# A filter network's arguments in turns, products on zeros in its pauses, and the filters of five units stored ahead of the rest

## The chip, the cores and the metric

The kernel runs on one core of a Trainium2 chip. The metric is the device time of one execution in microseconds; the median of several runs stands for a kernel. The profile shows one execution; its engines are PE (TensorE, matmuls; PEld is its weight load), DVE (VectorE), ACT (ScalarE), POOL (GpSimd) and SP (SyncE, which here issues the transfers; SPq is its sequencer).

## The reference

The input x is (4, 64, 256, 256) in float32. Layer 0 is a long two-dimensional convolution per channel, whose filter is the outer product of two one-dimensional filters of 256 taps, made by two small networks with sines:

```
def implicit_filter(z, w1, b1, w2, b2, w3, b3, wo, freq, t, deltas):
    h = sin(freq * (z @ w1 + b1))
    h = sin(freq * (h @ w2 + b2))
    h = sin(freq * (h @ w3 + b3))
    return (h @ wo) * exp(-t * abs(deltas))
hx, hy = implicit_filter(z, X...), implicit_filter(z, Y...)
k = transpose(einsum('ijk,imk->ijmk', hx, hy)[0], (2, 0, 1))
y = irfft2(rfft2(x, (512, 512)) * rfft2(k, (512, 512)) / 512)[..., :256, :256]
x = y + x * bias[:, None, None]
```

Layer 1 whitens the channels: the covariance of every ninth sample, five Newton-Schulz steps to its inverse square root, and one 64 x 64 matrix applied to all of x with the mean taken off.

## The kernel before

The convolution runs as two Toeplitz products per unit. A unit is one channel of two of the four images; there are 128 units (two sweeps of 64 channels), with the input x[q] as one transfer of 512 KB. `make_v(q)` multiplies x by the Toeplitz matrix of the one direction (f = 0), `make_y(q)` multiplies the result by that of the other (f = 1). TensorE takes them in the order v(0), v(1), y(0), v(2), y(1), v(3), and so on. Each product has two images and two halves; a half is four lines (667 to 670): three matmuls of 256 columns on high and low parts of the operands in the rounded type, and one plain float32 matmul of 128 columns, which runs as two passes. Line 782 is the matmul of the whitening at the end, in tiles of 1 MB (the transform).

The filters come first. The network for both directions runs as one 128-row network: line 654 is the first matmul, line 658 the other three; between them DVE makes the argument (lines 500 to 506: bias and frequency, the number of turns by adding and subtracting a large constant, three subtractions of parts of two pi, a clamp) and ACT takes the sine (line 451). In layer 0, DVE also makes the sampling mask (lines 509 to 513). DVE waits at line 496, and PE ahead of line 654, for all four parameter transfers. Line 520 multiplies by the decay and raises `filt_ready`.

SP stores the filters once (line 295, 128 rows of 1.5 KB), waits for it, and then loads for units 0 to 2 their Toeplitz source (`load_hankel`, line 262, two transfers of 128 KB, one a direction: 128 rows that each begin one element further). Then it stores fifteen more copies (line 301), waits for all of them, and from unit 3 on reads each sixteenth of the rows from another copy. Buffers: three for the filters as loaded, five for x, two for results. ACT flips and rounds the loaded filters (`flip`, lines 425 and 426), DVE takes the low part (`split_t`, line 534); ACT rounds x (`round_x`, line 435), POOL takes its low part (`split_x`, line 367). When a product v is done, ACT copies and rounds it (lines 442 and 444) and DVE splits it (line 525); when y is done, DVE adds bias times x (`finish_y`, line 545) into a result buffer once the earlier store out of it has landed (`y_stored`), and SP stores it (`store_y`, line 272).

All transfers are issued by SP in program order, and a wait holds what stands behind it. Its loop is

```
for q in range(UNITS):
    load_x(q + 4)
    store_y(q - 1)
    load_hankel(q + 5)
    load_kept(q)
```

DVE's loop has per unit `split_v(q)`, `finish_y(q - 1)`, `split_t(q + 2)` and the sum of the masked samples of unit q - 2; ACT's has `round_v(q)`, `round_x(q + 2)`, `flip(q + 2)`.

Of the kernel before, what the change touches and what calls it, by code (L numbers as in the profile page):

```python
# [6 lines left out]
F32 = mybir.dt.float32  # L7
F32R = mybir.dt.float32r
I32 = mybir.dt.int32
ALU = mybir.AluOpType  # L10
# [14 lines left out]

COPIES = 16
COPY_PITCH = 2 * C * GLEN + 1024 + 128
MAGIC = 1.5 * 2.0 ** 23
TWO_PI = 2 * math.pi
PI_HI = 6.28125  # L30
PI_MID = math.floor((TWO_PI - PI_HI) * 2.0 ** 21) / 2.0 ** 21
PI_LO = TWO_PI - PI_HI - PI_MID
PI_BELOW = 3.1415925
# [33 lines left out]
def conv_whiten(nc, x, first, hidden, columns, bias, out):  # L67
    g_dram = nc.dram_tensor("filters", [COPIES, COPY_PITCH], F32, kind="Internal").ap()
    y_dram = nc.dram_tensor("convolved", [SWEEPS * P, ROWS * XW], F32, kind="Internal").ap()

    with ExitStack() as ctx:
        def sb(name, shape, dt=F32):
            return ctx.enter_context(nc.sbuf_tensor(name, shape, dt))

        def sem(name):
            return ctx.enter_context(nc.semaphore(name))
# [45 lines left out]
        small = sb("small", [P, 8])  # L122
        col = sb("col", [P, 4])
        chan_i, chan, rate = sb("chan_i", [P, 1], I32), sb("chan", [P, 1]), sb("rate", [P, 1])


        arg, turns, hid, pos_f, pos, decay = (kept[:, k * S:(k + 1) * S] for k in range(6))
        pos_i = pos_f.bitcast(I32)
# [41 lines left out]

        params_loaded, bias_loaded, w_zeroed = sem("params_loaded"), sem("bias_loaded"), sem("w_zeroed")
        pool_step, ident_ready = sem("pool_step"), sem("ident_ready")
# [3 lines left out]
        decay_ready, filt_ready, filt_stored = sem("decay_ready"), sem("filt_ready"), sem("filt_stored")  # L176
        copies_stored = sem("copies_stored")
        x_loaded = [sem(f"x_loaded{k}") for k in range(X_SLOTS)]
        hankel_loaded = [sem(f"hankel_loaded{k}") for k in range(H_SLOTS)]
# [46 lines left out]
        last_y, last_x = LAST % 2, LAST % X_SLOTS  # L226

        block = ctx.enter_context(nc.Block())

        @block.sync  # L230
        def _(sp):
            sp.dma_start(first_sb, first).then_inc(params_loaded, 16)
            sp.dma_start(col[:], columns).then_inc(params_loaded, 16)

            sp.wait_ge(w_zeroed, 1)
            for k in range(2):
                h = slice(k * ORDER, (k + 1) * ORDER)
                sp.dma_start(w_sb[h, :, h], hidden[h, :].rearrange("p (l n) -> p l n", l=3)
                             ).then_inc(params_loaded, 16)

# [7 lines left out]
            def load_hankel(q):  # L248
                if q >= UNITS:
                    return  # L250
                k = q % H_SLOTS

                wait(sp, flipped, q - H_SLOTS + 1)
                wait(sp, t_lo_done, q - H_SLOTS + 1)
                for f in range(2):
                    at = (f * C + q % C) * GLEN
                    if q < H_SLOTS:
                        src = bass.AP(tensor=g_dram.tensor, offset=at, ap=[[1, P], [1, S]])
                    else:
                        src = bass.AP(tensor=g_dram.tensor, offset=at,  # L260
                                      ap=[[COPY_PITCH + P // COPIES, COPIES], [1, P // COPIES], [1, S]])
                    sp.dma_start(hankel[k][:, f, :], src).then_inc(hankel_loaded[k], 16)  # L262
# [89 lines left out]
        def _(pool):  # L352
# [8 lines left out]
            def split_x(q):  # L361
                if q >= UNITS:
# [54 lines left out]
        def _(act):  # L417
            def flip(q):
                if q >= UNITS:
                    return  # L420
                k, h = q % T_SLOTS, q % H_SLOTS
                act.wait_ge(hankel_loaded[h], 32 * (q // H_SLOTS + 1))
# [58 lines left out]
        def _(dve):  # L481
# [13 lines left out]
            nc.vector.tensor_scalar(rate[:], rate[:], 1.0 / (S - 1), None, ALU.mult).then_inc(rate_ready, 1)  # L495
            dve.wait_ge(params_loaded, 16 * 4)
            for layer in range(3):

                dve.wait_ge(f_mm, layer + 1)
                chained(nc.vector.tensor_scalar(arg, ps[:, 0, 0:S], col[:, layer:layer + 1], col[:, 3:4],  # L500
                                                ALU.add, ALU.mult))
                chained(nc.vector.tensor_scalar(turns, arg, 1.0 / TWO_PI, MAGIC, ALU.mult, ALU.add))
                chained(nc.vector.tensor_scalar(turns, turns, MAGIC, None, ALU.subtract))
                for part in (PI_HI, PI_MID, PI_LO):
                    chained(nc.vector.scalar_tensor_tensor(arg, turns, -part, arg, ALU.mult, ALU.add))  # L505
                nc.vector.tensor_scalar(arg, arg, PI_BELOW, -PI_BELOW, ALU.min, ALU.max).then_inc(f_dve, 1)
                if layer == 0:
                    dve.wait_ge(index_ready, 1)
                    chained(nc.vector.tensor_copy(idx, index.bitcast(I32)))
                    chained(nc.vector.tensor_scalar(near, idx, 1.0 / STRIDE, MAGIC, ALU.mult, ALU.add))  # L510
                    chained(nc.vector.tensor_scalar(near, near, MAGIC, float(STRIDE), ALU.subtract, ALU.mult))
                    chained(nc.vector.tensor_tensor(idx, idx, near, ALU.subtract))
                    nc.vector.tensor_scalar(mask[:], idx, 0.0, None, ALU.is_equal).then_inc(mask_ready, 1)
                dve.wait_ge(f_sin, layer + 1)
            dve.wait_ge(decay_ready, 1)

            chained(nc.vector.tensor_scalar(decay[0:C, :], decay[0:C, :], 1.0 / (2 * S), None, ALU.mult))
            dve.wait_ge(filt_zeroed, 1)
            dve.wait_ge(f_mm, 4)
            nc.vector.tensor_tensor(filt[:, 0:S], ps[:, 0, 0:S], decay, ALU.mult).then_inc(filt_ready, 1)  # L520

            def split_v(q):
# [31 lines left out]

            split_t(0)
            split_t(1)
# [94 lines left out]
        def _(pe):  # L651
            mm = nc.tensor.matmul
            pe.wait_ge(params_loaded, 16 * 4)
            mm(ps[:, 0, 0:S], first_sb[:, 0:2 * ORDER], first_sb[:, 2 * ORDER:], start=True, stop=True
               ).then_inc(f_mm, 1)
            for layer in range(3):
                pe.wait_ge(f_sin, layer + 1)
                mm(ps[:, 0, 0:S], w_sb[:, layer, :], hid, start=True, stop=True).then_inc(f_mm, 1)

            pe.wait_ge(filt_ready, 1)  # L660

# [12 lines left out]
            def make_v(q):  # L674
# [3 lines left out]
                pe.wait_ge(x_lo_done, q + 1)  # L678
                pe.wait_ge(t_lo_done, q + 1)

# [135 lines left out]
```

## Time and profile before

| | us |
|---|---|
| median of 3 runs (lowest, highest) | 929.42 (927.54, 931.83) |
| the profiled execution: time | 929.32 |
| the profiled execution: span, first to last instruction | 927.3 |
| TensorE busy (share of the span) | 854.4 (92%) |
| VectorE busy | 578.9 (62%) |
| GpSimd busy | 494.4 (53%) |
| ScalarE busy | 400.7 (43%) |

Busy time says how long an engine had an instruction in work, not what it was worth: matmuls are pipelined, and their ends are modelled. The engines' shares are averages over the filters at the start, the convolution, the whitening matrix and its transform, so a single stage is to be read by its own stretch of the span.

### The profile page before, as it was taken

The numbers are of one execution on the slowest core, as the hardware profiler recorded it, in microseconds if no ns is written. First come the engines' busy times: TensorE is split into PE (matmuls) and PEld (weight loads), VectorE is DVE, ScalarE is ACT, GpSimd is POOL, SyncE is SP. The second block draws the span as 40 slices with busy tenths as digits, with TensorE's granted clock in tenths as the row PEclk, the third lists the DMA queues.
The fourth block names the chain that finished last, engine by engine and source line by source line (L and its number), as shares of the span: only waits on it lengthen the run. The fifth ranks groups of instructions, "written<-read, shape, count | busy, mean of one in ns | idle before, by whom it ended". The sixth has DMA issues, their size and how long they took to land.

```text
span 927.3 us, 16068 instructions
## 1 busy us (share of the span) xinstructions
PE 854.4 (92%) x6202; PEld 717.6 (77%) x6202; DVE 578.9 (62%) x640; ACT 400.7 (43%) x716; POOL 494.4 (53%) x278
## 2 busy tenths in 40 slices
PE   2799999999999999999999999998999999877773
PEld 0799999999999999999999999998544444323221
DVE  5398888888888866877768887876333333322221
ACT  2355555555555535555455555551233333222220
POOL 2298888888888866777768877873000000000000
PEclk9999999999999999999999999999999999999997
DMA  3799989989988886999999999997999999999998
GB/s 107 235 319 290 281 288 283 287 286 285 283 284 289 283 279 209 354 344 314 323 321 341 359 342 324 329 325 264 408 394 428 425 427 427 427 427 427 427 428 345
DMA packets 99351, 306.39 MB, mean 330 GB/s; under 512 B 13483, under 2 KB 48332, under 8 KB 84684
## 3 DMA queue, kind: packets, MB, share of 16 engines
q1 hardware_dynamic: 99276, 305.37, 92.4%
q8 instruction: 49, 0.80, 0.3%
q14 instruction: 26, 0.21, 0.1%
HBM read 167.96 MB, written 137.36 MB: 329 GB/s over the span
## 4 chain that ended last, share of the span: by engine, by line
PE 73%; DMA 17%; DVE 3%; SPq 3%; issue 1%; ACT 1%; DVEq 0%; ACTq 0%
PE ps L670 21%; PE ps L782 15%; PE ps L667 12%; PE ps L668 11%; PE ps L669 11%; DMA arena<-convolved 11%; DMA convolved<-arena 4%; PE ps L702 2%; DMA arena<-x 1%; SPq L262 1%; DVE arena L545 1%; SPq L272 1%; SPq L318 1%; DVE arena L505 1%; PE ps L722 0%
## 5 line engine op out<-in xcount | busy, mean ns | idle before, releaser
L670 PE MATMUL ps<-arena 128*128 128x128 f32 x2048 | 394.1, 274 | 0.0
L667 PE MATMUL ps<-rounded 128*128 128x256 f32 x1024 | 373.9, 365 | 10.8 <-DVE rounded L534 8.7
L401 POOL TENSOR_TENSOR arena<-arena,mask 128x1024 f32<-128x1024 f32 x126 | 326.1, 2588 | 68.0 <-DVE arena L545 67.7
L670 PEld LDWEIGHTS ps<-arena 128*128 128x128 f32 x2048 | 315.7, 190 | 0.0
L669 PE MATMUL ps<-rounded 128*128 128x256 f32 x1024 | 288.5, 282 | 0.0
L668 PE MATMUL ps<-rounded 128*128 128x256 f32 x1024 | 288.2, 281 | 0.0
L782 PE MATMUL ps<-arena 128*128 128x512 f32 x488 | 216.3, 597 | 27.9 <-DMA arena<-convolved 27.8
L545 DVE SCALAR_TENSOR_TENSOR arena<-arena,bias_sb,ps 128x1024 f32<-128x1024 f32 x127 | 162.5, 1280 | 91.9 <-DMA convolved<-arena 47.7
L782 PEld LDWEIGHTS ps<-arena 128*128 128x128 f32 x488 | 90.7, 190 | 152.5 <-issue 104.5
L667 PEld LDWEIGHTS ps<-rounded 128*128 128x128 f32 x1024 | 197.0, 192 | 12.1 <-issue 12.0
L367 POOL TENSOR_TENSOR rounded<-arena,rounded 128x512 fp32r<-128x512 f32 x128 | 165.3, 1291 | 72.3 <-ACT rounded L435 70.8
L668 PEld LDWEIGHTS ps<-rounded 128*128 128x128 f32 x1024 | 197.4, 193 | 0.0
L669 PEld LDWEIGHTS ps<-rounded 128*128 128x128 f32 x1024 | 193.1, 189 | 0.0
L647 DVE TENSOR_SCALAR arena<-ps,small 128x1024 f32<-128x1024 f32 x64 | 82.1, 1283 | 173.1 <-PE ps L782 173.1
L553 DVE TENSOR_REDUCE arena<-arena 128x116 f32<-128x1044 f32 x126 | 155.5, 1234 | 0.0
L477 ACT ACTIVATE arena<-ps,small 128x1024 f32<-128x1024 f32 x64 | 71.3, 1114 | 191.2 <-PE ps L782 191.2
L442 ACT COPY arena<-ps 128x512 f32<-128x512 f32 x128 | 75.1, 587 | 161.0 <-PE ps L670 161.0
L525 DVE TENSOR_TENSOR rounded<-ps,rounded 128x512 fp32r<-128x512 f32 x128 | 88.0, 688 | 31.6 <-ACT rounded L444 31.5
L435 ACT CAST rounded<-arena 128x512 fp32r<-128x512 f32 x128 | 80.4, 628 | 54.8 <-DMA arena<-x 54.8
L534 DVE TENSOR_TENSOR rounded<-arena,rounded 128x512 fp32r<-128x512 f32 x128 | 91.8, 717 | 11.5 <-ACT rounded L426 11.5
L425 ACT COPY arena<-arena 128x256 f32<-128x256 f32 x128 | 51.8, 405 | 76.7 <-PE ps L670 66.1
L426 ACT CAST rounded<-arena 128x512 fp32r<-128x512 f32 x128 | 78.9, 617 | 0.0
(93 smaller groups left out, 194.3 us busy)
## 6 DMA issues: line engine op xcount, KB each, us to landing
arena<-x SPq DMA_DIRECT2D x128, 512.0 KB, 5.5
convolved<-arena SPq DMA_DIRECT2D x256, 256.0 KB, 5.4
out<-arena SPq DMA_DIRECT2D x64, 1024.0 KB, 14.6
arena<-convolved SPq DMA_DIRECT2D x47, 1024.0 KB, 18.9
arena<-filters SPq DMA_DIRECT2D x256, 128.0 KB, 4.7
arena<-convolved SPq DMA_DIRECT2D x28, 512.0 KB, 6.2
filters<-arena SPq DMA_DIRECT2D x16, 192.0 KB, 3.5
rounded<-convolved SPq DMA_DIRECT2D x3, 1024.0 KB, 10.7
```

The costliest lines, as they stand in the source:

```text
L367: nc.gpsimd.tensor_tensor(x_lo[k], row_block(q % X_SLOTS, 0), x_hi[k].bitcast(F32), ALU.subtract).then_inc(x_lo_done, 1)
L401: nc.gpsimd.tensor_tensor(masked_of(k, 0, PER), by_image(y_sb[k]), mask_of(q // C, 0, PER), ALU.mult).then_inc(masked_done, 1)
L525: nc.vector.tensor_tensor(v_lo[k], ps_v[k][:, :, 0:S], v_hi[k].bitcast(F32), ALU.subtract).then_inc(v_lo_done, 1)
L534: nc.vector.tensor_tensor(t_lo[k], hankel[h][:, :, ::-1], t_hi[k].bitcast(F32), ALU.subtract).then_inc(t_lo_done, 1)
L545: nc.vector.scalar_tensor_tensor(y_sb[k], x_sb[q % X_SLOTS], bias_sb[:, q % C:q % C + 1], ps_y[k].rearrange("p a n -> p (a n)"), ALU.mult, ...
L553: nc.vector.tensor_reduce(z_of(q % C), grouped(q % 2, 0, BLOCKS), AX_X, ALU.add).then_inc(z_done, 1)
L647: nc.vector.tensor_scalar(places[out_at[t]][:, TW // 2:TW], src, small[:, 6:7], None, ALU.add).then_inc(t_dve, 1)
L667: mm(wide, hi[:, b, cols], t_hi[k][:, f, :], start=True, stop=False)
L668: mm(wide, hi[:, b, cols], t_lo[k][:, f, :], start=False, stop=False)
L669: mm(wide, lo[:, b, cols], t_hi[k][:, f, :], start=False, stop=False)
L670: last = mm(o[:, b, m * S + P:(m + 1) * S], block1[:, b, cols], t_f32[k][:, f, :], start=False, stop=True)
L782: last = mm(ps[:, bank(t, u) + r, :], dmat, places[k][:, w:w + IMG], start=True, stop=True)
```

## The change

In the network, the argument is made in turns: frequency is divided by two pi once (a fifth column of `col`), DVE adds bias and multiplies, rounds to the nearest whole number by adding a large constant, and one operation gives minus the fraction of a turn; ACT's sine multiplies by minus two times a little less than pi. The factor on the decay is taken ahead of the layers, the mask behind `filt_ready`. The parameter transfers get semaphores of their own, and the first matmul waits for its own only. TensorE gets products on a zeroed tile in pauses (`warm_up`): two ahead of the first matmul, two or three behind each layer's, fifteen behind the last.

The filters of units 0 to 4 (`AHEAD`) go to a DRAM tensor of their own, in one store a direction that writes all sixteen copies of five rows, one issued by SP and one by ACT; units 0 to 4 read from there, all from spread copies. Behind the loads of units 0 to 4 (with x(4) pulled ahead of unit 3's), SP stores all filters in four transfers of four copies each, and waits for them ahead of unit 5's load. For unit 0, the flip, the split and TensorE's waits go by direction. `round_x(0)` moves behind ACT's store, `round_x(1)` behind unit 0's flips.

```diff
         def _(sp):
-            sp.dma_start(first_sb, first).then_inc(params_loaded, 16)
-            sp.dma_start(col[:], columns).then_inc(params_loaded, 16)
+            sp.dma_start(first_sb, first).then_inc(first_loaded, 16)
+            sp.dma_start(col[:, 0:4], columns).then_inc(columns_loaded, 16)
...
+        def copies_of(dram, k, n, row, rows):
+            return bass.AP(tensor=dram.tensor, offset=k * COPY_PITCH + row * GLEN,
+                           ap=[[GLEN, rows], [COPY_PITCH, n], [1, GLEN]])
+
+        def store_filters(eng, f):
+            eng.wait_ge(filt_ready, 1)
+            eng.dma_start(copies_of(first_dram, 0, COPIES, f * C, AHEAD),
+                          filt[f * C:f * C + AHEAD, :].unsqueeze(1).to_broadcast([AHEAD, COPIES, GLEN])
+                          ).then_inc(first_stored[f], 16)
...
-            sp.wait_ge(filt_ready, 1)
-            sp.dma_start(bass.AP(tensor=g_dram.tensor, offset=0, ap=[[GLEN, 2 * C], [1, GLEN]]), filt
-                         ).then_inc(filt_stored, 16)
-            sp.wait_ge(filt_stored, 16)
-            for q in range(H_SLOTS):
+            store_filters(sp, 0)
+            for q in range(AHEAD):
+                if q == H_SLOTS:
+                    load_x(AHEAD - 1)
                 load_hankel(q)
-            for k in range(1, COPIES):
-                sp.dma_start(bass.AP(tensor=g_dram.tensor, offset=k * COPY_PITCH, ap=[[GLEN, 2 * C], [1, GLEN]]), filt
-                             ).then_inc(copies_stored, 16)
-            sp.wait_ge(copies_stored, 16 * (COPIES - 1))
-            for q in range(H_SLOTS, 5):
-                load_hankel(q)
-
+            for k in range(0, COPIES, COPIES // 4):
+                sp.dma_start(copies_of(g_dram, k, COPIES // 4, 0, 2 * C),
+                             filt.unsqueeze(1).to_broadcast([P, COPIES // 4, GLEN])).then_inc(filt_stored, 16)
             for q in range(UNITS):
-                load_x(q + 4)
+                if q > 0:
+                    load_x(q + 4)
                 store_y(q - 1)
+                if q == 0:
+                    sp.wait_ge(filt_stored, 16 * 4)
                 load_hankel(q + 5)
...
+            nc.gpsimd.memset(idle, 0.0).then_inc(idle_ready, 1)
             nc.gpsimd.memset(w_sb, 0.0).then_inc(w_zeroed, 1)
...
-            round_x(0)
             for layer in range(3):
                 act.wait_ge(f_dve, layer + 1)
-                nc.scalar.activation(hid, arg, ACT.Sin).then_inc(f_sin, 1)
+                nc.scalar.activation(hid, rest, ACT.Sin, scale=-2.0 * PI_BELOW).then_inc(f_sin, 1)
+            store_filters(act, 1)
+            round_x(0)
+
+            for f in range(2):
+                act.wait_ge(first_hankel[f], 16)
+                nc.scalar.copy(t_hi[0][:, f, :], hankel[0][:, f, ::-1]).then_inc(first_hi, 1)
+                flat = nc.scalar.copy(t_f32[0][:, f, :], hankel[0][:, f, :P - 1:-1])
+                flat.then_inc(flipped if f else first_flat, 1)
             round_x(1)
-            flip(0)
             flip(1)
...
-                chained(nc.vector.tensor_scalar(arg, ps[:, 0, 0:S], col[:, layer:layer + 1], col[:, 3:4],
+                chained(nc.vector.tensor_scalar(arg, ps[:, 0, 0:S], col[:, layer:layer + 1], col[:, 4:5],
                                                 ALU.add, ALU.mult))
-                chained(nc.vector.tensor_scalar(turns, arg, 1.0 / TWO_PI, MAGIC, ALU.mult, ALU.add))
-                chained(nc.vector.tensor_scalar(turns, turns, MAGIC, None, ALU.subtract))
-                for part in (PI_HI, PI_MID, PI_LO):
-                    chained(nc.vector.scalar_tensor_tensor(arg, turns, -part, arg, ALU.mult, ALU.add))
-                nc.vector.tensor_scalar(arg, arg, PI_BELOW, -PI_BELOW, ALU.min, ALU.max).then_inc(f_dve, 1)
-                if layer == 0:
...
+                chained(nc.vector.tensor_scalar(near_int, arg, MAGIC, None, ALU.add))
+                nc.vector.scalar_tensor_tensor(rest, near_int, MAGIC, arg, ALU.subtract, ALU.subtract
+                                               ).then_inc(f_dve, 1)
...
-            split_t(0)
+            for f in range(2):
+                dve.wait_ge(first_hi, f + 1)
+                split = nc.vector.tensor_tensor(t_lo[0][:, f, :], hankel[0][:, f, ::-1],
+                                                t_hi[0][:, f, :].bitcast(F32), ALU.subtract)
+                split.then_inc(t_lo_done if f else first_lo, 1)
             split_t(1)
...
-            pe.wait_ge(params_loaded, 16 * 4)
+            def warm_up(n):
+
+                for _ in range(n):
+                    mm(ps[:, 5, 0:S], idle[:, 0:P], idle, start=True, stop=True)
+
+            pe.wait_ge(idle_ready, 1)
+            warm_up(2)
+            pe.wait_ge(first_loaded, 16)
             mm(ps[:, 0, 0:S], first_sb[:, 0:2 * ORDER], first_sb[:, 2 * ORDER:], start=True, stop=True
                ).then_inc(f_mm, 1)
             for layer in range(3):
+                warm_up(2 if layer == 0 else 3)
+                if layer == 0:
+                    pe.wait_ge(hidden_loaded, 16 * 2)
                 pe.wait_ge(f_sin, layer + 1)
                 mm(ps[:, 0, 0:S], w_sb[:, layer, :], hid, start=True, stop=True).then_inc(f_mm, 1)
 
+            warm_up(15)
             pe.wait_ge(filt_ready, 1)
...
                 pe.wait_ge(x_lo_done, q + 1)
-                pe.wait_ge(t_lo_done, q + 1)
+                if q == 0:
+                    pe.wait_ge(first_flat, 1)
+                    pe.wait_ge(first_lo, 1)
+                else:
+                    pe.wait_ge(t_lo_done, q + 1)
...
                 pe.wait_ge(v_lo_done, q + 1)
+                if q == 0:
+                    pe.wait_ge(flipped, 1)
+                    pe.wait_ge(t_lo_done, 1)
```

## Rows read from the trace of the kernel before

**Rows 1.** The page: the span, and PE's busy tenths in 40 equal slices.

```profile
span 927.3 us, 16068 instructions
...
PE   2799999999999999999999999998999999877773
```

**Rows 2.** Stages: window and length, busy time (count) by engine, clock, DMA share, GB/s.

```profile
29.55:35.20 5.65, 5.62 (x26) 5.65 (x27) 0.69 (x1) 1.71 (x5) 0.00 (x0) 1.00 1.07 396
...
40.00:53.20 13.20, 13.20 (x116) 13.20 (x116) 10.47 (x10) 7.40 (x15) 9.37 (x6) 1.00 0.95 290
...
100.00:300.00 200.00, 200.00 (x1737) 200.00 (x1736) 161.81 (x175) 108.89 (x216) 174.24 (x88) 1.00 0.91 286
```

**Rows 3.** The chain that ended last, in order of time: start us, us, what.

```profile
2.36 2.12 DMA arena<-hidden
...
16.29 0.55 DVE arena L500
...
21.05 0.44 DVE arena L520
21.50 1.87 DMA filters<-arena
...
23.75 4.01 DMA arena<-filters
...
30.55 0.43 PE ps L670 x2
```

**Rows 4.** Instructions in order of time, 0 to 22 us: start us, us, what.

```profile
0.73 0.42 POOL L370 MEMSET arena<- 128x384 f32 x1 [0.29 <-POOLq L807]
0.74 0.43 SPq L232 DMA_DIRECT2D arena<-first  x1
...
2.81 0.51 ACT L447 ACTIVATE arena<-arena,rate 128x256 f32<-128x256 f32 x1 [0.80 <-DVE rate L495]
...
11.55 0.54 DVE L500 TENSOR_SCALAR arena<-ps,col 128x256 f32<-128x256 f32 x1
12.12 0.29 DVE L502 TENSOR_SCALAR arena<-arena 128x256 f32<-128x256 f32 x1
...
12.78 1.34 DVE L505 SCALAR_TENSOR_TENSOR arena<-arena 128x256 f32<-128x256 f32 x3
...
14.48 0.42 ACT L451 ACTIVATE arena<-arena 128x256 f32<-128x256 f32 x1 [4.32 <-DVE arena L506]
...
14.95 1.22 PE L658 MATMUL ps<-arena 128*128 128x256 f32 x2 [3.52 <-ACT arena L451]
```

**Rows 5.** PE alone in order of time, 28 to 37 us.

```profile
30.35 0.63 PE L670 MATMUL ps<-arena 128*128 128x128 f32 x2
...
31.42 0.63 PE L670 MATMUL ps<-arena 128*128 128x128 f32 x2
...
35.45 0.28 PE L669 MATMUL ps<-rounded 128*128 128x256 f32 x1
```

**Rows 6.** Transfers: issues, KB each, median us to landing; extremes; GB/s over 23:30.

```profile
arena<-filters SPq DMA_DIRECT2D x1, 128.0 KB, 2.6
...
filters<-arena SPq DMA_DIRECT2D x16, 192.0 KB, 3.5
...
convolved<-arena SPq DMA_DIRECT2D x2, 256.0 KB, 5.3
...
DMA to landing us min/median/max: 1.9/4.6/7.5
...
GB/s 0 0 0 0 0 0 0 35 99 105 82 88 70 94 99 105 117 94 100 94 88 100 217 269 328 263 158 117 217 310 316 304 222 263 357 375 395 419 395 395
```

**Rows 7.** SP's issues in order of time, 20 to 75 us.

```profile
37.60 2.50 SPq L262 DMA_DIRECT2D arena<-filters  x4
```

**Rows 8.** The transform: PE's waits (us, times, longest), and line 782's durations (ns).

```profile
PE ps L782 <- DMA arena<-convolved: 27.8, 23, 1.3
...
L782 PE MATMUL ps<-arena x488: 592/592/697, 658.6 to 912.3; 128*128 128x512 f32 x163
```

More of the change, by code:

```diff
@@ L26 @@
 COPIES = 16
+AHEAD = 5
 COPY_PITCH = 2 * C * GLEN + 1024 + 128
@@ L29 @@
 TWO_PI = 2 * math.pi
-PI_HI = 6.28125
-PI_MID = math.floor((TWO_PI - PI_HI) * 2.0 ** 21) / 2.0 ** 21
-PI_LO = TWO_PI - PI_HI - PI_MID
 PI_BELOW = 3.1415925
@@ L68, in conv_whiten @@
     g_dram = nc.dram_tensor("filters", [COPIES, COPY_PITCH], F32, kind="Internal").ap()
+    first_dram = nc.dram_tensor("first_filters", [COPIES, COPY_PITCH], F32, kind="Internal").ap()
     y_dram = nc.dram_tensor("convolved", [SWEEPS * P, ROWS * XW], F32, kind="Internal").ap()
@@ L122, in conv_whiten @@
         small = sb("small", [P, 8])
-        col = sb("col", [P, 4])
+        col = sb("col", [P, 5])
         chan_i, chan, rate = sb("chan_i", [P, 1], I32), sb("chan", [P, 1]), sb("rate", [P, 1])
-        arg, turns, hid, pos_f, pos, decay = (kept[:, k * S:(k + 1) * S] for k in range(6))
+        arg, near_int, hid, pos_f, pos, decay = (kept[:, k * S:(k + 1) * S] for k in range(6))
+        rest = kept[:, 14 * S + MASK_COLS:15 * S + MASK_COLS]
+        idle = y_all[:, 0:S]
         pos_i = pos_f.bitcast(I32)
@@ L169, in conv_whiten @@
         ps_y = [ps[:, 4 + 2 * k:6 + 2 * k, :] for k in range(2)]
-        params_loaded, bias_loaded, w_zeroed = sem("params_loaded"), sem("bias_loaded"), sem("w_zeroed")
+        first_loaded, columns_loaded, hidden_loaded = sem("first_loaded"), sem("columns_loaded"), sem("hidden_loaded")
+        bias_loaded, w_zeroed, idle_ready = sem("bias_loaded"), sem("w_zeroed"), sem("idle_ready")
+        first_stored = [sem(f"first_stored{f}") for f in range(2)]
+        first_hankel = [sem(f"first_hankel{f}") for f in range(2)]
+        first_hi, first_flat, first_lo = sem("first_hi"), sem("first_flat"), sem("first_lo")
         pool_step, ident_ready = sem("pool_step"), sem("ident_ready")
@@ L177, in conv_whiten @@
         copies_stored = sem("copies_stored")
+        turns_ready = sem("turns_ready")
         x_loaded = [sem(f"x_loaded{k}") for k in range(X_SLOTS)]
@@ L238, in _ @@
                 sp.dma_start(w_sb[h, :, h], hidden[h, :].rearrange("p (l n) -> p l n", l=3)
-                             ).then_inc(params_loaded, 16)
+                             ).then_inc(hidden_loaded, 16)
             def load_x(q):
@@ L256, in load_hankel @@
                     at = (f * C + q % C) * GLEN
[L257 to L261, printed above, removed]
+                    spread = [[COPY_PITCH + P // COPIES, COPIES], [1, P // COPIES], [1, S]]
+                    if q < AHEAD:
+                        sp.wait_ge(first_stored[f], 16)
+                        src = bass.AP(tensor=first_dram.tensor, offset=at, ap=spread)
+                        sp.dma_start(hankel[k][:, f, :], src
+                                     ).then_inc(hankel_loaded[k] if q else first_hankel[f], 16)
+                        continue
+                    src = bass.AP(tensor=g_dram.tensor, offset=at, ap=spread)
                     sp.dma_start(hankel[k][:, f, :], src).then_inc(hankel_loaded[k], 16)
@@ L421, in flip @@
                 k, h = q % T_SLOTS, q % H_SLOTS
-                act.wait_ge(hankel_loaded[h], 32 * (q // H_SLOTS + 1))
+                act.wait_ge(hankel_loaded[h], 32 * (q // H_SLOTS + (1 if h else 0)))
                 wait(act, y_mm, q - T_SLOTS + 1)
@@ L495, in _ @@
             nc.vector.tensor_scalar(rate[:], rate[:], 1.0 / (S - 1), None, ALU.mult).then_inc(rate_ready, 1)
-            dve.wait_ge(params_loaded, 16 * 4)
+            dve.wait_ge(columns_loaded, 16)
+            nc.vector.tensor_scalar(col[:, 4:5], col[:, 3:4], 1.0 / TWO_PI, None, ALU.mult).then_inc(turns_ready, 1)
+            dve.wait_ge(decay_ready, 1)
+            nc.vector.tensor_scalar(decay[0:C, :], decay[0:C, :], 1.0 / (2 * S), None, ALU.mult).then_inc(turns_ready, 1)
+            dve.wait_ge(turns_ready, 2)
@@ L504, in _ @@
-                for part in (PI_HI, PI_MID, PI_LO):
-                    chained(nc.vector.scalar_tensor_tensor(arg, turns, -part, arg, ALU.mult, ALU.add))
-                nc.vector.tensor_scalar(arg, arg, PI_BELOW, -PI_BELOW, ALU.min, ALU.max).then_inc(f_dve, 1)
-                if layer == 0:
[L508 to L513, printed above, removed]
+                chained(nc.vector.tensor_scalar(near_int, arg, MAGIC, None, ALU.add))
@@ L520, in _ @@
             nc.vector.tensor_tensor(filt[:, 0:S], ps[:, 0, 0:S], decay, ALU.mult).then_inc(filt_ready, 1)
+            dve.wait_ge(index_ready, 1)
+            chained(nc.vector.tensor_copy(idx, index.bitcast(I32)))
+            chained(nc.vector.tensor_scalar(near, idx, 1.0 / STRIDE, MAGIC, ALU.mult, ALU.add))
+            chained(nc.vector.tensor_scalar(near, near, MAGIC, float(STRIDE), ALU.subtract, ALU.mult))
+            chained(nc.vector.tensor_tensor(idx, idx, near, ALU.subtract))
+            nc.vector.tensor_scalar(mask[:], idx, 0.0, None, ALU.is_equal).then_inc(mask_ready, 1)
             def split_v(q):
```

2 lines of the change are left out of this document (removed).

## The prediction

> **What bounds the kernel now.** I read the page first: its slices say whether one engine fills the span [rows 1]. TensorE is at nine tenths from the third slice to the transform at the end, and at two and seven tenths in the first two, so the loss that an early change can touch is the prologue. Then the stages [rows 2]: in 100:300 TensorE is busy 200.00 of 200.00 us, with 1737 matmuls; a unit has 40 (two products, two images, two halves, five passes), so it takes 200/(1737/40) = 4.61 us and one of its two products 2.30 us. In 40:53.2 it has no gap either. So whatever moves the first products moves the end, if what feeds them keeps up; the transform that follows starts when the last product ends and moves along.
>
> Third, the chain in order of time for the first 30 us [rows 3]: the parameters land at 4.48, a layer of the filter network takes 4.74 us (DVE starts it at 11.55 and the next at 16.29 [rows 3, 4]), the filters are ready at 21.49, stored in 1.87 us, read back in 4.01 us, flipped and split, and the first product starts at 29.58.
>
> Fourth, that first product: the line 670 pair of one half starts at 30.35 and of the next at 31.42, 1.07 us apart; in 100:300 a half takes 2.30/4 = 0.576. At 35.45 stands one of the first short matmuls, 0.28 us [rows 5]. Those up to about 35.2 thus ran at 1.2 GHz and later ones at 2.4, though the granted-clock column reads 1.00 in both stretches [rows 2]; I go by the spacing. The rise came after about 5.6 us of unbroken products, and cost half of that, 2.8 us. A start at 29.58 at half speed equals one at 32.4 at full speed. In front of the first product of unit 5 (call it V5) stand nine products (V0 V1 Y0 V2 Y1 V3 Y2 V4 Y3), 9 x 2.305 = 20.75 us: V5 starts at 53.1 now. I compare the two kernels at V5.
>
> **The change, part by part.**
>
> *The first matmul* no longer waits for all parameters. The landing of the first transfer isn't shown; the last parameter transfer took 2.12 us from its issue [rows 3], so one issued at 0.74 [rows 4] lands at 2.86. Above, it can't be later than 4.48, when all had landed. I take 2.9, as it is the same kind of transfer. The two products on zeros ahead start at about 1.1 (a memset of 256 columns, 0.42 x 256/384 = 0.28 us [rows 4], ahead of the others) and take 0.86 each at half speed: a line 670 pair of 128 columns takes 0.43 there, so one of 256 columns twice that [rows 3]. They end at 2.8, just in time. Matmul to DVE is 1.34 (14.95 to 16.29): DVE starts layer 0 at 4.24, not 1.34 behind the 4.53 or so of now.
>
> The memset pushes GpSimd's chain by 0.28: the exponential (0.51 at 2.81) ends near 3.6, and the scaling of the decay, moved ahead of the layers (0.3 us), near 3.9; this is hidden until 4.24. The sine's table load goes ahead of its wait, beside DVE's first layer. If this cover failed, the cost is tenths.
>
> *A layer* before: DVE 2.93, ACT 0.47, TensorE 1.34. After: bias and frequency 0.57, rounding 0.33, one two-input operation 0.46 (a third of 1.34 with its gap), ACT 0.47, TensorE 1.34: 3.17 us [rows 3, 4]. With TensorE at full speed its pair takes 0.43 less: 2.74. The zero products (three between layers, 0.86 or 0.43 each) are done before the sine, or 0.24 late at half speed. Work on TensorE begins at 1.1, and 5.6 us of it raised the clock before, so I take one slow layer and two fast: 3.17 + 2.74 + 2.74 = 8.65, and 0.44 for the last multiply. Filters ready: F = 4.24 + 8.65 + 0.44 = 13.3, bound above by 14.7 (all slow, with the 0.24 twice). I use 13.4, against 21.49.
>
> *The mask's five DVE operations* (under 2 us) move from the shadow of layer 0's matmul to just behind F, where DVE would idle until the first filters are back at F+4.5. Hidden: the mask is first used after the first result.
>
> *Rounding of x(0)* moves behind ACT's wait for F and the store that it issues. With the split on GpSimd it is done by about F+2.5, and V0 comes later. Behind ACT's wait stands nothing sooner.
>
> *Store and read back.* Before, 1.87 us for all 128 rows in one copy, and 4.01 for both halves of unit 0's filters, read from that one copy; from the spread copies into an empty queue at 37.6 a half took 2.6 [rows 3, 6, 7]. After: sixteen copies of five rows, 123 KB for each direction, on two queues. Not shown; below, 1.87 (0.2 MB); above, 3.5, the median of the copies with a full queue. I take 1.87, as the queue is empty. The read is like the one of 2.6. V0 then needs only the x direction: half a rounding and half a split, 0.9 us with gaps. V0 can start at F + 0.05 + 1.87 + 2.6 + 0.9 = F+5.4.
>
> *Fifteen zero products* stand ahead of V0 on TensorE. They start about F-0.9 and take 6.45 at full speed: until F+5.5. So V0 starts at F+5.5 = 18.9, at full speed. If nothing were late after, V5 would start at 18.9 + 20.75 = 39.65, and 13.4 us are gained.
>
> *What is late next: the four transfers of all filters.* Before, the fifteen copies had landed when SP went on at 37.6 [rows 7], 15.5 us ahead of V5. Now SP first issues the filters of units 0 to 4; those of unit 4 wait for unit 1's split. Unit 1's filters land at F + 1.9 + 3 x 0.63 (issues, 2.50/4) + 2.6 = F+6.4, flip and split bring F+8.3 (V1 wants that at F+7.8; hidden by what follows), two issues F+9.5. Then 4 x 786 KB = 3.15 MB. In 29.55:35.20, when the fifteen copies went, DMA moved 396 GB/s [rows 2]: 8.0 us, with 1.3 to the first byte, 0.6 of reads ahead and 0.6 at the end. So SP's wait ends at S = F+20. Behind it are queued unit 5's filters, x(5), the store of result 0, and all of later units. Result 0's store is issued at S+1.9 (1.25 for two filter issues, 0.6 for x) and its second half lands 0.57 + 5.3 later [rows 6]: S+7.7. Finishing result 2 writes the same buffer, so DVE waits there, and the split of unit 5's filters stands behind it on DVE: 1.28 + 0.8 gives S+9.8 = F+29.8. TensorE waits for that split: V5 at 43.3, 3.6 us later than it could. After it a unit needs about 4 us of SP and DMA time against TensorE's 4.61, so the lag isn't paid twice. The store's latency is bound below by 3.5 us (the copies) and above by 7.5 (the longest of the filter transfers) [rows 6]: V5 1.8 sooner or 2.2 later. If the four went at 290 GB/s, the rate of 40:53.2 [rows 2], it were 2.9 later. I take 396, because nothing else is queued.
>
> **Sum.** V5 53.1 to 43.3: 9.8 us. The profiled execution took 929.32 us (span 927.3 and 2.0 outside it); the median of the runs is 929.42, the same. 929.32 - 9.8 = 919.5.
>
> **Rivals.**
> - *No stall* (915.9): if S came before F+16.4, the 13.4 us stay whole. For it: stores of results held TensorE nowhere in 40:53.2 [rows 2]. Against: 3.15 MB must pass one SP wait.
> - *Five rows, five engines* (920.9): if each first store used five of sixteen DMA engines, both the same, 246 KB would pass at 5/16 of 396 GB/s in 2.0 us, not 0.6, and with receipts all after F is about 1.4 later. For it: only the first stores have few rows; no row here shows such a shape. The Trainium skill (DMA: Bandwidth & Descriptors, "Why a DMA increments its semaphore by 16 and not by 1") says a transfer is split over the largest count up to 16 that divides the slower dimension of both sides, always the lowest-numbered engines; here that is five. By that rule the time would be 920.9; no run yet shows it.
> - *Clock falls again in the stall* (922.3): 3.6 us of idle ahead of V5, then 5.6 us at half speed once more, 2.8 us. For it: the first rise took that. Against: after the transform's 23 waits, none over 1.3 us, no matmul of its line took near double (592 ns, at most 697) [rows 8]. The Trainium skill (TensorE: Matmul & The Clock Gate, "Loop structure matters more than you think") says a wait for a DMA between products brings the half rate back; by that it would be 922.3.
> - *Zeros don't raise the clock*, the change not doing what it says (926.4): F is 14.7, fifteen products take 12.9, V0 starts at 26.7 at half speed, only 2.9 us sooner. Against: TensorE is as occupied by zeros. No row shows either.
> - *Slower* (943.8): the four transfers read each row of the filters four times over. If they ran at some 97 GB/s, the rate of the reads from the single copy from 24.6 us on [rows 6], they would take 32.4 us, V5 would be 24.4 later than forecast: 14.6 us lost. They decide for slower by 0.5% (4.65 us) from 8.0 + 9.8 + 4.65 = 22.4 us, or 140 GB/s. Against: stores of the same rows went at 396.
>
> **How the numbers follow.** Chances: forecast 0.51, no stall 0.17, five engines 0.12, clock falls 0.10, zeros 0.06, slow transfers 0.04. About 0.5% is what this kernel's measurement tells from no change; the first four are faster by more (0.90), zeros within it, slow transfers beyond it. The forecast's own bounds are 917.7 to 922.4. The range, 915.3 to 923.5, takes in the first four and F at its upper bound.
>
> **What would show it.** Three DVE operations a layer and 2.7 to 3.2 us; filters ready near 13.4; V0 near 18.9 at the short spacing; four filter transfers issued near 23 and landed near 33; DVE's finish of result 2 waiting for the result store, and TensorE 2 to 5 us idle ahead of V5 near 43, then none. Wrong if the first products keep the 1.07 spacing, if the four transfers take over 12 us, or if no wait stands at V5.

## The result, and the profile after

The changed kernel takes 925.18 us (median of 20 runs, 920.21 to 933.28) against 929.23 for the kernel before beside it: ratio 0.9951, 95% interval 0.9927 to 0.9975. That is 4 us gained where 9.8 were forecast; 925.18 lies above the range's end of 923.5. The profiled execution has a span of 922.9 us. Medians and ratios in this document are of fast executions; two slow ones, of 934.56 us (without zeros) and of 1081.13 us (one transfer a unit, at a granted clock of 0.75), are left out.

The page's slices of the changed kernel, TensorE and its clock:

```profile
PE   8989999999999999999999999998999999877773
...
PEclk9989999999999999999999999999999999999997
```

Against [rows 1], the two low slices at the start are gone; the first and the third now stand at eight tenths, and the clock's third slice too. Where the start went, in order of time (start us, us, what, idle before and its releaser):

```profile
5.80 0.42 ACT L471 ACTIVATE arena<-arena 128x256 f32<-128x256 f32 x1 [0.94 <-DVE arena L535]
...
9.03 0.42 ACT L471 ACTIVATE arena<-arena 128x256 f32<-128x256 f32 x1 [2.81 <-DVE arena L535]
...
11.83 0.42 ACT L471 ACTIVATE arena<-arena 128x256 f32<-128x256 f32 x1 [2.38 <-DVE arena L535]
...
13.13 0.42 DVE L540 TENSOR_TENSOR arena<-ps,arena 128x256 f32<-128x256 f32 x1 [1.34 <-PE ps L699]
...
13.59 0.29 SPq L241 DMA_DIRECT2D first_filters<-arena  x1
13.59 0.53 ACTq L241 DMA_DIRECT2D first_filters<-arena  x1
...
18.79 3.79 SPq L278 DMA_DIRECT2D arena<-first_filters  x6
21.29 0.40 ACT L477 CAST rounded<-arena 128x256 fp32r<-128x256 f32 x1 [6.51 <-DMA arena<-first_filters]
...
22.30 0.36 PE L710 MATMUL ps<-rounded 128*128 128x256 f32 x1 [2.82 <-DVE rounded L584]
```

The sines are 3.23 and 2.80 apart (4.74 a layer before [rows 3, 4]) and the filters are ready at 13.55: the network did what was forecast. Then the two first stores, issued at 13.59, let SP go on only at 18.79: 5.2 us, against 1.87 in [rows 3]. The read takes 2.5. TensorE had ended its zero products at 19.47 and waited 2.82 us for V0.

TensorE alone, from V0 to V5, the first product of unit 5 (the sixth unit):

```profile
23.07 0.28 PE L711 MATMUL ps<-rounded 128*128 128x256 f32 x1
23.19 0.35 PE L712 MATMUL ps<-rounded 128*128 128x256 f32 x1
...
23.63 0.56 PE L710 MATMUL ps<-rounded 128*128 128x256 f32 x1
...
26.74 0.36 PE L710 MATMUL ps<-rounded 128*128 128x256 f32 x1
...
44.48 0.38 PE L713 MATMUL ps<-arena 128*128 128x128 f32 x2
49.85 0.55 PE L710 MATMUL ps<-rounded 128*128 128x256 f32 x1 [4.99 <-issue]
...
54.03 0.36 PE L710 MATMUL ps<-rounded 128*128 128x256 f32 x1
```

V0 begins at full speed, its matmuls double from 23.3 to 26.7, and V5 (49.85) comes after 5.0 us of idle, at half speed until 53.9. Why V5 waits is on SP's queue and on DVE:

```profile
26.57 4.17 SPq L321 DMA_DIRECT2D filters<-arena  x4
38.64 1.17 SPq L282 DMA_DIRECT2D arena<-filters  x2
39.85 0.60 SPq L263 DMA_DIRECT2D arena<-x  x1
40.49 1.13 SPq L292 DMA_DIRECT2D convolved<-arena  x2
```

```profile
35.67 1.28 DVE L572 SCALAR_TENSOR_TENSOR arena<-arena,bias_sb,ps 128x1024 f32<-128x1024 f32 x1 [0.51 <-PE ps L713]
...
47.87 1.28 DVE L572 SCALAR_TENSOR_TENSOR arena<-arena,bias_sb,ps 128x1024 f32<-128x1024 f32 x1 [8.09 <-DMA convolved<-arena]
49.06 0.69 DVE L561 TENSOR_TENSOR rounded<-arena,rounded 128x512 fp32r<-128x512 f32 x1
```

What DMA moved over 26:39 (GB/s in 40 slices):

```profile
GB/s 353 293 158 243 177 306 333 380 367 427 388 350 367 336 397 369 388 388 317 383 383 383 369 378 373 374 359 383 378 369 383 293 76 38 28 24 24 19 0 0
```

SP issues the four transfers at 26.57 and waits for them until 38.64; the stream of some 370 GB/s ends near 36.4, and a thin tail and the landing take the last 2.2 us. Only then does SP take unit 5's filters, x(5) and the store of result 0, which lands 7.4 us after its issue. DVE stands 8.09 us ahead of the finish of result 2, with the split of unit 5's filters behind it (49.06), and TensorE behind that.

A handy mark for the start as a whole is the time at which DVE begins its finish of result 6 (the kernel before, then this one):

```profile
67.29 1.28 DVE L545 SCALAR_TENSOR_TENSOR arena<-arena,bias_sb,ps 128x1024 f32<-128x1024 f32 x1 [0.61 <-PE ps L670]
...
65.95 1.28 DVE L572 SCALAR_TENSOR_TENSOR arena<-arena,bias_sb,ps 128x1024 f32<-128x1024 f32 x1 [0.61 <-PE ps L713]
```

Up to 150 us TensorE has no gap behind it in either profile, so this execution gained 1.3 us at the start. The other 3 us of its span it gained later. They can't be laid to the change: from the finish of result 20 to the end, where the kernels do the same work, the fourteen profiles of this document take from 791.7 to 798.3 us. A second profile of the changed kernel (below) has the mark at 62.93. Below, the mark stands beside the time.

### The profile page after: what moved, and what is told of

Read it like the earlier page. It is cut to its first block, busy times and chain, and to the rows that moved or that the text cites. A ratio compares the mean times of both kernels' runs of the same rounds, so it can differ in the third digit from the quotient of the medians.

```text
span 922.9 us, 16153 instructions
## 1 busy us (share of the span) xinstructions
PE 867.1 (94%) x6252; PEld 728.6 (79%) x6252; DVE 572.5 (62%) x630; ACT 401.2 (43%) x718; POOL 494.9 (54%) x279
## 4 chain that ended last, share of the span: by engine, by line
PE 82%; DMA 12%; issue 2%; DVE 1%; POOL 0%; ACT 0%; SPq 0%; DVEq 0%; POOLq 0%
PE ps L713 24%; PE ps L832 16%; PE ps L710 13%; PE ps L711 13%; PE ps L712 13%; DMA arena<-convolved 11%; PE ps L752 2%; PE ps L687 1%; DMA first_filters<-arena 1%; PE ps L772 0%; ACT arena L504 0%; POOL arena L421 0%; DVE arena L678 0%; DMA arena<-first_filters 0%; DVE arena L572 0%
## 5 line engine op out<-in xcount | busy, mean ns | idle before, releaser
L561 DVE TENSOR_TENSOR rounded<-arena,rounded 128x512 fp32r<-128x512 f32 x127 | 89.7, 706 | 1.9 <-ACT rounded L447 1.9
```

What stands on the lines that cost most here:

```text
L561: nc.vector.tensor_tensor(t_lo[k], hankel[h][:, :, ::-1], t_hi[k].bitcast(F32), ALU.subtract).then_inc(t_lo_done, 1)
```

## The experiments

Ratios are to the kernel before, in runs on the same chip (930.32 us beside *SP's wait later*, *Sixteen rows*, *The network alone* and *The storage alone*; 931.15 beside *Four copies*, *Both mended*, *Longer zeros* and *No zeros*; 930.92 beside the last four).

**SP's wait later.** The wait moves behind the store of result 0.

```diff
                 store_y(q - 1)
-                if q == 0:
+                if q == 1:
                     sp.wait_ge(filt_stored, 16 * 4)
-                load_hankel(q + 5)
+                    load_hankel(5)
+                if q > 0:
+                    load_hankel(q + 5)
```

> Edit: SP waits for the four filter transfers, and issues unit 5's filters, only behind x(5) and the store of result 0. Theory (SP's wait holds the store of result 0, and with it DVE and TensorE): DVE's 8.1 us wait ahead of the finish of result 2 falls under 1 us, the 5.0 us gap of TensorE ahead of V5 falls under 1 us, the clock doesn't fall a second time, the finish of result 6 comes near 59 instead of 65.95, and the time is about 7 us below the changed kernel, near 918. Rival (the DMA engines are full with the four transfers, whatever the order): the gap stays over 3 us and the time near 925.

921.37 us, ratio 0.9900 (0.9865 to 0.9934). Store 0 is issued at 33.08 and DVE's finish of result 2 now waits 1.70 us:

```profile
33.08 2.68 SPq L292 DMA_DIRECT2D convolved<-arena  x2
38.97 2.47 SPq L282 DMA_DIRECT2D arena<-filters  x4
```

```profile
41.80 1.28 DVE L574 SCALAR_TENSOR_TENSOR arena<-arena,bias_sb,ps 128x1024 f32<-128x1024 f32 x1 [1.70 <-DMA convolved<-arena]
```

V5 comes at 46.19 after a gap of 1.01 us, without a second fall of the clock; result 6 is at 61.01, 4.9 us sooner than in the changed kernel's first profile (7 were expected; that unit 5's filters, still behind the wait, are the next to be late is argued) and 1.9 sooner than in its second. The stall goes with the place of the wait.

**Sixteen rows.** The first stores write sixteen rows a direction.

```diff
-            eng.dma_start(copies_of(first_dram, 0, COPIES, f * C, AHEAD),
-                          filt[f * C:f * C + AHEAD, :].unsqueeze(1).to_broadcast([AHEAD, COPIES, GLEN])
+            eng.dma_start(copies_of(first_dram, 0, COPIES, f * C, ROWS_AHEAD),
+                          filt[f * C:f * C + ROWS_AHEAD, :].unsqueeze(1).to_broadcast([ROWS_AHEAD, COPIES, GLEN])
```

> Edit: the first stores write sixteen rows a direction instead of five. Theory (five rows use five of the sixteen DMA engines, as the DMA share of 0.2 to 0.3 says): three times the bytes land sooner, in 2 to 3 us instead of 5.2; SP's wait ends near 36 instead of 38.6, V5 comes 2 to 3 us sooner, time about 2.5 us below the changed kernel, near 922.5. Rival (the cost is one of reading few partitions many times, or of sixteen writes a row): 5 us or more, up to 16 us, and the time is the same or longer.

925.89 us, 0.9959 (0.9936 to 0.9983); result 6 at 64.24. My theory missed: 3.2 times the bytes land in 5.3 and 5.5 us, not in 2 to 3, and the time is that of the changed kernel. That is the rival's forecast, at the lower end of its 5 to 16 us. Transfers of the changed kernel in 13.4:19, then of this one in 13:19 (busy share of the 16 DMA engines in 40 slices, in tenths; packets; landing):

```profile
DMA  0000000142232223323332222323222222210000
...
DMA packets 170, 0.25 MB, mean 44 GB/s; under 512 B 10, under 2 KB 170, under 8 KB 170
```

```profile
DMA  0000000038887998999999999999999897952000
...
DMA packets 544, 0.79 MB, mean 131 GB/s; under 512 B 32, under 2 KB 544, under 8 KB 544
...
first_filters<-arena SPq DMA_DIRECT2D x1, 384.0 KB, 5.3
first_filters<-arena ACTq DMA_DIRECT2D x1, 384.0 KB, 5.5
```

The busy share is two to three tenths with five rows and nine with sixteen. Beside the rows of 1.5 KB (160 and 512 packets) stand 10 and 32 small ones, 5 and 16 a store: five engines worked, then sixteen. In both an engine had sixteen packets a store, 32 in all: one row, sixteen times. So the landing may go by the packets of one engine, whatever the bytes and the number of engines, and the next run tests that.

**Four copies.** Four copies of sixteen rows: 4 packets an engine and store, 8 in all, as many as in the one copy before.

```diff
+FIRST_ROWS, FIRST_COPIES = 16, 4
...
+            eng.dma_start(copies_of(first_dram, 0, FIRST_COPIES, f * C, FIRST_ROWS),
...
+                        turns_of = [[FIRST_COPIES, P // FIRST_COPIES], [COPY_PITCH + 1, FIRST_COPIES], [1, S]]
+                        src = bass.AP(tensor=first_dram.tensor, offset=at, ap=turns_of)
```

> Edit: the first stores write four copies of sixteen rows (98 KB less than a third of the sixteen-row run's bytes a direction), and units 0 to 4 read row p from copy p modulo 4. Theory (a store's landing goes by the packets that one DMA engine gets: 8 in 1.87 us before, 32 in 5.2 and 5.3 us with five and with sixteen rows): 4 packets an engine and direction, 8 in all, land in 1.9 to 2.2 us; V0 near 19.5; the four transfers and V5 about 3.2 us sooner, the gap ahead of V5 as long or longer, finish of result 6 near 62.7 instead of 65.95; time near 922. Rival (a store of few partitions is slow whatever its packets): 4 us or more, time as the changed kernel.

922.55 us, 0.9921 (0.9895 to 0.9948).

```profile
first_filters<-arena SPq DMA_DIRECT2D x1, 96.0 KB, 2.4
first_filters<-arena ACTq DMA_DIRECT2D x1, 96.0 KB, 2.6
```

Fewer packets an engine land sooner (1.9 to 2.2 us were expected). As an engine has one row a store in all three runs, the number of its packets is also how often it reads that one row; which of the two sets the price was not tried apart. V0 starts at 19.91, 0.6 us behind the zero products, and result 6 is at 61.16, 4.8 us sooner than in the changed kernel's first profile. The gap ahead of V5 is still 3.9 us, as SP's wait is where it was. By mark and time this mend and the moved wait are worth about the same.

**The network alone**, with the storage of before:

> The network with arguments in turns and the products on zeros, with the storage, the reads and the splits of before. Theory (the network's part gives its gain in full, and the storage loses it): filters ready near 13.6, V0 8.1 us later near 21.6, no gap ahead of V5, so 8 us gained, and up to 10.7 where the clock stays up: 919 to 921.5. Rival (any earlier start is given back downstream): near 925, with a gap ahead of one of the first units.

922.88 us, 0.9930 (0.9903 to 0.9957), result 6 at 60.01: 7.3 us of the 8 forecast at the mark, and a time above the theory's 921.5. V0 follows its zero products after 2.2 us, at full speed, and stays there:

```profile
21.52 0.35 PE L692 MATMUL ps<-rounded 128*128 128x256 f32 x1 [2.20 <-DVE rounded L547]
...
35.78 0.36 PE L692 MATMUL ps<-rounded 128*128 128x256 f32 x1 [2.50 <-issue]
```

A gap of 2.5 us comes at unit 3, whose filters now wait for the fifteen copies (SP goes on at 30.67): the theory had no gap, the rival had one here, and what the clock won is given back there.

**The storage alone**, with the network of before and no zero products:

> The storage of the change (stores of five rows, four transfers, SP's wait ahead of unit 5) with the network of before and no products on zeros. Theory (storage costs): filters ready at 21.5, V0 near 30.2, SP's wait ends near 46.6, V5 near 57.8 and slow, against 53.1 before: 5 to 7 us lost, 934 to 936. Rival (storage gains by itself, as it is there to do): 929 or less.

934.66 us, 1.0042 (1.0016 to 1.0068), slower than before. SP's wait ends at 47.00 and V5 comes at 56.52 after a gap of 3.01 us, at full speed where slow was expected:

```profile
56.52 0.35 PE L694 MATMUL ps<-rounded 128*128 128x256 f32 x1 [3.01 <-issue]
```

Result 6 is at 72.50, 5.2 us later than before. By these two runs the network wins 7 us and the storage loses 4 to 5. On top of the new network the loss shows at the mark (60.01 for the network alone against 65.95 and 62.93) but not in the times: 0.9930 stands beside the changed kernel's 0.9951 and, in a second set of runs, 0.9929.

**Both mended.** Four copies of sixteen rows, and the wait behind the store of result 0.

> Four copies of sixteen rows, and SP's wait behind the store of result 0. Theory: both losses go, V0 near 19.5 without a fall of the clock behind the zeros, no gap over 1 us ahead of V5, finish of result 6 near 57.5 to 58 (67.29 before), about 12 us below the kernel before: 917 to 918, faster than both kernels. Rival (the DMA engines are then full and hold unit 5's filters): gap of 2 us or more ahead of V5, 920 or more.

919.33 us, 0.9884 (0.9850 to 0.9918), below both kernels, and 11.8 us below the kernel before beside it (about 12 were expected). Result 6 is at 57.55, as the theory had it; the gap ahead of V5 of 1.47 us lies between the theory's 1 and the rival's 2, and the median between 918 and 920. So the theory holds for the most part, with a remainder that the run without the wait looks into.

**Longer zeros.** The wait moved as in the first run, and `warm_up(22)` for `warm_up(15)`.

> SP's wait behind the store of result 0, and 22 zero products instead of 15 behind the last layer, so that they reach V0. Theory (TensorE's idle 3 us ahead of V0 let the clock fall at 23.4): no half-speed products from V0 on; V1 to V4 about 1.5 us sooner than in the run with the wait alone, of which the end keeps 0 to 1.5, as unit 5's filters are then late: 920 to 921.4. Rival (the fall comes from the switch of operands, not from the idle time): half-speed products from about 23.4 again.

924.39 us, 0.9940 (0.9912 to 0.9968). In the profile the theory holds: the zero products reach V0 at 22.23, no matmul up to V5 runs at half speed, result 0 is at 30.07 instead of 31.38 and result 6 at 59.82 instead of 61.01. The time doesn't show that 1.2 us: its interval overlaps that of the first run, and the median is higher. What it won in the runs is unclear.

**No zeros.** The changed kernel without any product on zeros.

> The changed kernel without any product on zeros. Theory (the zeros raise the clock, but what they win is taken back by the wait ahead of V5, which goes by the filters' time): layers of 3.2 us, filters ready near 14.3 instead of 13.55, V0 near 23.1 and slow for 5 to 6 us, V5 0.8 us later than with them, time 0 to 1.5 us above the changed kernel. Rival (the zeros are what gains): 3 us or more above it, 928 to 929.

926.25 us, 0.9946 (0.9916 to 0.9975): the same as with them. Filters ready at 13.95, V0 at 22.77 at half speed, result 0 finished 1.5 us later (32.58). Then V5's wait takes it up: V5 at 48.05, result 6 at 63.70, within what two profiles of the changed kernel span. In the change as it stands, the zeros buy nothing that shows.

**Products in the gap.** 22 products on the identity ahead of V5.

```diff
+                if q == 5:
+                    pe.wait_ge(x_lo_done, q)
+                    pe.wait_ge(v_lo_done, q - 1)
+                    for _ in range(22):
+                        mm(ps[:, 2, 0:P], ident[:], ident[:], start=True, stop=True)
```

> The changed kernel with 22 products on the identity (0.22 us each at full speed) ahead of V5, where TensorE waits 5.0 us. Theory (the clock falls in that gap, and V5 and Y4 then run at half speed for 4.0 us): V5 starts when it did, with DVE's wait for the store of result 0 unchanged, but without a half-speed product; finish of result 6 near 64 instead of 65.95; time 2 us below the changed kernel. Rival (the lost time at V5 is only the wait): finish of result 6 and time as the changed kernel.

```profile
45.12 5.08 PE L725 MATMUL ps<-ident 128*128 128x128 f32 x44
49.95 0.36 PE L710 MATMUL ps<-rounded 128*128 128x256 f32 x1
```

V5 starts where it did, at full speed, and result 6 is at 64.17: the 1.8 us gained are those of the clock. The time is 927.14, 0.9949 (0.9925 to 0.9973), no gain where 2 us were expected: where the gap is shorter, as in the second profile of the change, 5 us of products outlast it. That reason is argued, not shown.

**No wait.** As both mended, but units 0 to 15 read the first store, and SP waits for the four transfers ahead of unit 16 alone.

> Four copies of sixteen rows, of which units 0 to 15 now read, so that SP waits for the four filter transfers only ahead of unit 16; their place in the queue is as in the change. Theory (what cost was SP's wait alone): no gap over 0.5 us up to unit 6, finish of result 6 near 55 to 55.5 (57.55 with the wait behind the store of result 0), time near 917, 2 us below the run of both. Rival (the transfers' 3.1 MB in the DMA queue hold x(5) and the store of result 0 even without a wait): finish of result 6 near 57 to 58 and the same time as the run of both.

919.19 us, 0.9868 (0.9835 to 0.9901). The theory that SP's wait is all falls here: result 6 is at 57.45, as with the wait. The window 30:40 shows why (busy by engine, clock, DMA share, GB/s), and DVE's wait ahead of result 2:

```profile
30.00:40.00 10.00, 10.00 (x89) 10.00 (x89) 4.53 (x6) 4.76 (x11) 6.32 (x4) 1.00 1.00 318
```

```profile
39.88 1.28 DVE L574 SCALAR_TENSOR_TENSOR arena<-arena,bias_sb,ps 128x1024 f32<-128x1024 f32 x1 [3.69 <-DMA convolved<-arena]
```

DMA is full, and the store of result 0, issued at 32.68 behind the 3.1 MB, holds DVE until 39.88 even when SP doesn't wait. So what is left is most likely DMA time; that the bytes alone set it was not tried.

**One transfer a unit**, behind the loads of units 1 to 4:

> As the run without the wait, and the four filter transfers go one a unit behind the filters' loads of units 1 to 4 instead of all ahead of the first result. Theory (SP's wait alone): as the run without the wait, 55 to 55.5 and near 917. Rival (a full DMA queue): where that run shows gaps, this one shows fewer, finish of result 6 at least 1.5 us sooner than there. A third way: DMA, busy 0.9 of the time in every unit, then pays the 8 us in gaps of tenths until unit 10, and the finish of result 6 comes later than there.

920.00 us, 0.9876 (0.9845 to 0.9908). The third way is nearest: up to result 3 TensorE waits for nothing (41.82, against 45.39 without the wait), then gaps of 0.80 and 2.31 us follow, longer than its tenths, and result 6 is at 61.50.

```profile
63.48 0.36 PE L713 MATMUL ps<-rounded 128*128 128x256 f32 x1 [2.31 <-issue]
...
64.67 0.56 PE L713 MATMUL ps<-rounded 128*128 128x256 f32 x1
```

Behind the second gap the clock fell, from 64.6 to 67.9. In time this run, the one without the wait and *Both mended* can't be told apart.

**The change again**, unedited:

> The changed kernel once more, unedited, for the scatter of a single profile: the store of result 0 landed 7.4 us after its issue in the first profile, and 5.2 in the run without zeros. Theory: the same gaps (2.8 us ahead of V0, 4 to 5 ahead of V5), the finish of result 6 between 62 and 66, time 924 to 926.

924.87 us, 0.9929 (0.9902 to 0.9957). Store 0 landed 4.9 us after its issue at 39.66, the gap ahead of V5 was 1.6 us, shorter than expected, and the clock stayed:

```profile
44.62 1.28 DVE L572 SCALAR_TENSOR_TENSOR arena<-arena,bias_sb,ps 128x1024 f32<-128x1024 f32 x1 [4.73 <-DMA convolved<-arena]
```

```profile
46.61 0.36 PE L710 MATMUL ps<-rounded 128*128 128x256 f32 x1 [1.63 <-issue]
```

Result 6 is at 62.93: at this mark two profiles of one kernel lie 3 us apart, through one store's landing and the clock that hangs on it. So a difference of 3 us between single profiles counts only where lines of the trace show what it is made of.

## Why the prediction was wrong, point by point

- *What bounds the kernel, the network, F*: right. F is 13.55 (13.4 forecast), the layers 3.2 and 2.8 us, and zeros raise the clock: the second layer's zero products already go at 0.49 us each (six passes in 1.46). The rival in which zeros don't raise it is out.
- *Store and read back*: here the first step failed. I priced the first stores at 1.87 us because the bytes were fewer and the queue empty; they took 5.2, beyond even the upper bound of 3.5. What the runs showed in its place: the price goes by the packets of one DMA engine, 32 here, and 8 both in the store of before and in the run with four copies, which lands in 2.4 to 2.6 us. It doesn't go by the bytes: three times as many, again 32 packets an engine, land in 5.3 and 5.5 us. Whether the number of packets or the repeats of one row set it stays open. The rival "five rows, five engines" had the engines right: the DMA share of two to three tenths fits five of sixteen. The rule of the Trainium skill (DMA: Bandwidth & Descriptors, "Why a DMA increments its semaphore by 16 and not by 1") that stood beside it agrees with the trace, with 5 small packets a store, and 16 with sixteen rows. But I gave the rival 1.4 us where the store cost 3.3, because I took the rate of a full stream: 32 packets in some 4 us are 0.125 us each, where the stream of 396 GB/s in [rows 2] makes 0.062 (both are estimates from these rows).
- *Fifteen zero products*: sized for V0 at F+5.5. V0 came at F+8.75, so they ended 2.8 us early and the clock fell behind them.
- *What is late next*: the mechanism was right in every link, SP's wait, the store of result 0, DVE's finish of result 2, the split behind it. The sizes were not. From F, the four transfers were issued 3.5 us later than forecast (the first store). They took 12.1 us instead of 10.5: the stream itself ended about when it should, and the landing behind it took 2.2 us where I had put 0.6. V5 followed SP's release by 11.2 instead of 9.8 in this execution, as the store of result 0 landed in 7.4 us instead of 5.9, and by 8.8 in the other. "The lag isn't paid twice" held in the first profile; in the second a gap of 0.52 us follows at 56.67. The rival *No stall* is out.
- *Clock falls again in the stall*: given 0.10, it happened in the first profile (4.0 us at half speed from V5 on, 2.0 lost; the products in the gap gave 1.8 back) and not in the second. The Trainium skill (TensorE: Matmul & The Clock Gate, "Loop structure matters more than you think") says that a long wait for a DMA between matmuls makes them run slow again; the trace agrees for this wait of 5.0 us, while after 1.6 us here and 3.0 in the run with the storage alone the clock stayed.
- *The sum for the profiled execution*: V5 at 49.85 and 2.0 of clock stand for 51.85 against 53.1 before, 1.3 us gained at the start instead of 9.8. Of the 8.5 missing, 3.7 came in by the time that the four transfers were issued, 1.5 in the transfers, 1.4 behind them and 2.0 by the clock (0.1 is rounding). In the second profile V5 comes at 46.61, 3.3 us later than forecast, and the four transfers had been issued 3.6 late: the first store's part is in both, the other parts change from execution to execution. By the mark, where the second profile gains 4.4 us, another 2.1 are lost behind V5, and of these only the 0.52 is a gap on TensorE. The 4 us of the first set of runs lie between the two profiles; the second set has 6 (930.92 to 924.87).
- *Slow transfers*: out; the four moved 3.15 MB in 12.1 us, the wait included. That is just over the 12 us named as a sign of being wrong, and by the landing, not the rate.

## What to carry to other kernels

Price a small transfer by the packets that one DMA engine gets (a row written sixteen times is sixteen of them), not by its bytes: a broadcast store of few rows can be slower than a plain one of all rows. Before a bulk transfer is put behind one wait of the issuing queue, list what is queued behind that wait and move what others need ahead of it; when the wait is gone, the same bytes still have to pass. A gain in a prologue is only kept as far as the next buffer that must come free, so follow each buffer through the first few units.

## What the runs showed of the hardware that was not expected

- Two stores in which each of sixteen engines writes one row sixteen times moved 0.79 MB in 5.3 and 5.5 us; in 29.55:35.20 of the kernel before DMA moved 396 GB/s. Why a packet takes about twice as long there was not tried; the four later stores, four copies of 128 rows, went at some 370 GB/s.
- Idle time alone doesn't tell when the clock falls: it fell after 2.82 us ahead of V0 (zero products before it) and after 2.31 in the run with one transfer a unit, and stayed after 3.01 us ahead of V5 in the run with the storage alone and after 2.20 and 2.50 with the network alone. The fall can come after the gap: in the changed kernel V0 ran for 1.0 us at full speed first.
- The granted-clock column reads 1.00 in stretches where the matmuls run at half speed from the start (30.00:35.00 of before, and 22.8:28 without zeros); only later falls show in it (0.51 in 23.30:26.70 and 0.50 in 49.85:53.90 of the changed kernel).
